# Field interaction on one core: stores of 32 blocks in two slots in place of 16 blocks in four

## The edit

A store takes 32 blocks (128 rows of 64 KB, 8 MB) in place of 16 (32 KB rows, 4 MB), and the ring has two slots in place of four. The output in DRAM has 62 parts in place of 124. The ring's size, the steps and the loads stay as they were.

```diff
-STORE_BLOCKS = 16
+STORE_BLOCKS = 32
...
-    STORE_SLOTS = 4
+    STORE_SLOTS = 2
```

## The computation

```python
xi = x[:, IDX_I, :]                                  # x: (4096, 32, 64) float32
xj = x[:, IDX_J, :]
out = jnp.einsum('bpd,ped->bpe', xi, W) * xj         # W: (496, 64, 64), out: (4096, 496, 64)
```

## The kernel as it stood

| what | value |
|---|---|
| median of 3 runs | 1326.93 us (1326.91 to 1327.14) |
| profiled execution | 1326.91 us, span 1325.1 us |
| TensorE matmul busy | 1162.7 us (88%) |
| VectorE busy | 1181.3 us (89%) |
| DMA moved | 562.40 MB, mean 424 GB/s |
| store queue, share of 16 engines' span | 91.5% |
| load queue, share of 16 engines' span | 7.5% |
| mean granted TensorE clock | 0.962 |

### Its profile

How to read it: one execution, slowest core, us unless ns; L and a number is a source line. 1 busy time by engine, 2 the same in 40 slices (tenths; PEclk the granted TensorE clock), 3 DMA queues, 4 the chain that set the end, 5 groups by cost and what they waited for, 6 DMA issues and landing times.

```text
span 1325.1 us, 9614 instructions
## 1 busy us (share of the span) xinstructions
PE 1162.7 (88%) x4096; PEld 327.4 (25%) x4096; DVE 1181.3 (89%) x1088; POOL 0.2 (0%) x4
## 2 busy tenths in 40 slices
PE   6999989988898798988889979899899998899890
PEld 2222222222222222222222222222222222222220
DVE  5999989989899798998999979899899998899991
POOL 0000000000000000000000000000000000000000
PEclk9999989999999998999999989999999998999995
DMA  9999999999999999999999999999999999999995
GB/s 394 435 428 431 432 425 431 437 423 425 434 433 433 424 428 428 433 432 424 428 432 433 434 424 427 432 431 433 424 426 431 433 434 421 426 437 429 435 432 247
DMA packets 21355, 562.40 MB, mean 424 GB/s; under 512 B 2368, under 2 KB 2368, under 8 KB 3392
## 3 DMA queue, kind: packets, MB, share of 16 engines
q1 hardware_dynamic: 17856, 520.10, 91.5%
q10 hardware_dynamic: 3456, 41.68, 7.5%
HBM read 41.68 MB, written 520.09 MB: 424 GB/s over the span
## 4 chain that ended last, share of the span: by engine, by line
DMA 59%; DVE 35%; issue 3%; PE 1%; DVEq 0%; ACTq 0%
DMA out_laid<-store_ring 59%; DVE store_ring L196 31%; DVE store_ring L192 4%; DMA w_t<-in_w 1%; PE products L225 1%; DVEq L125 0%; ACTq L164 0%
## 5 line engine op out<-in xcount | busy, mean ns | idle before, releaser
L225 PE MATMUL products<-x_t,w_t 64*128 64x512 f32 x4096 | 1162.7, 654 | 130.1 <-DVE store_ring L196 104.8
L196 DVE TENSOR_TENSOR store_ring<-products,x_t 128x1024 f32<-128x1024 f32 x960 | 1096.0, 1216 | 113.5 <-DMA out_laid<-store_ring 98.3
L225 PEld LDWEIGHTS products<-x_t,w_t 64*128 64x128 f32 x4096 | 327.4, 190 | 964.6 <-DVE store_ring L196 865.0
L192 DVE TENSOR_TENSOR store_ring<-products,x_t 64x512 f32<-64x512 f32 x128 | 87.8, 686 | 2.0
L249 POOL MEMSET const-bfloat16-1.0<- 128x1 bf16 x1 | 0.1, 102 | 0.0
L249 POOL MEMSET const-uint8-127<- 128x1 uint8 x1 | 0.1, 102 | 0.0
L249 POOL MEMSET const-float32-0.0<- 128x1 f32 x1 | 0.1, 99 | 0.2 <-issue 0.2
L249 POOL MEMSET const-float32-1.0<- 128x1 f32 x1 | 0.1, 99 | 0.0
## 6 DMA issues: line engine op xcount, KB each, us to landing
out_laid<-store_ring SPq DMA_DIRECT2D x124, 4096.0 KB, 30.3
x_t<-in_x ACTq DMA_DIRECT2D x16, 2048.0 KB, 20.1
w_t<-in_w ACTq DMA_DIRECT2D x8, 992.0 KB, 20.6
```

The source lines that it names most:

```text
L192: last = nc.vector.tensor_tensor(store_ring[half(h), at:at + COLS], products[half(h), slot, h * COLS:(h + 1) * COLS], x_t[half(h), m, :], ...
L196: last = nc.vector.tensor_tensor(store_ring[:, at:at + 2 * COLS].rearrange("p (q b) -> p q b", q=2), products[:, slot, :].rearrange("p (q ...
L225: last = nc.tensor.matmul(products[:, slot, banks[h] * COLS:(banks[h] + 1) * COLS], w_t[half(h), at:at + P], x_t[half(h), sender // 2, :], ...
```

## Expected

The prediction took the DMA engines as the bound, with VectorE close behind. The kernel before, the gaps and the later start summed as 1327 + 43 + 6 = 1376 us, range 1336 to 1412.

## Measured

The kernel now needs 4.4% more time.

The changed kernel takes 1385.92 us (1383.8 to 1388.55) against 1326.93 us: ratio 1.0445, 95% interval 1.0433 to 1.0457, so 59 us slower.

The account below looks back on a forecast made before the run.

Parts of the forecast that it names:

- The bound: From 100 to 1280 us: DMA engines busy throughout at 430 GB/s, VectorE close behind with 19.05 us per new store.
- The gap: At each pair of stores: refill 22.1 us against about 20.7 us of transfer, so 31 x 1.4 = 43 us.
- The bound without any help from loads: Gaps between stores where no load falls in: up to 31 x 2.6 = 80 us.
- Issue and landing: Time around a store's transfer, last product to first bytes and last bytes to landing: up to 3.8 us, taken as 3.
- The start: First store leaves about 9.5 us later, mostly covered by the initial loads: 4 to 8 us more, summed as 6.
- The rival that counted on a cheap hand-over: Issue and landing under 1.5 us, refill hidden behind the store in flight: about 1328 us, no change; chance of same 0.06.

## Afterwards

### Why the prediction was right, and which terms were off

**Main cause.** The DMA engines run dry when the ring's two slots change hands: 22 times over 31 pairs of stores, for 1.8 to 4.2 us each and 61 us together, where they never ran dry in the middle of the kernel before. A freed slot needs some 19 us of VectorE's work plus the time around a store's transfer, from its issue to its first packet and from its last to its landing, and only the transfer of the one other store, 19.4 us, is there to cover that. In a round without loads this leaves a gap of 2.07 us (a round of 40.87 us for two transfers of 19.4 us). Two runs show it from both sides. With stores of 32 KB rows, issued and released two at a time, the kernel took 1384.84 us, as slow as the changed one (1385.92 us). With two slots and 64 KB rows kept but half of each block's columns left out after the first tile, so that a refill is short, it took 1332.97 us.

**The bound was named rightly.** The prediction took the DMA engines as the bound with VectorE close behind, and expected the loss as slack, not as work. The stores' engine time stayed at 1213 us and VectorE's work at 1179.3 us, while its waits for landings rose from 98.3 to 164.3 us and the DMA rate fell from 430 to 407 GB/s.

**The gap was sized too small.** The prediction set it at 1.4 us a pair, 43 us in all, by giving the covering transfer its average share of x loads (20.7 us in place of 19.5). Loads come in only some of the rounds, so an average share of them covers nothing in the others: where none comes, the gap is 2.07 us with refills like the one of that round. Where one comes, it can fill the gap, as from 310 to 398 us (DMA share 1.00), or delay a landing and widen the next gap, as at 685 us (4 us). Together the gaps are 61 us, 2 us a pair. The bound without any help from loads, 2.6 us a pair or 80 us, was too high: the truth lay between the two.

**Issue and landing were sized well, in part by luck.** They were taken as 3 us, from TensorE's 11.0 us wait for the first loads; a store that nothing was queued before took 22.62 us for 19.4 us of transfer, so 3.2 us, and the next of its slot, issued at 949.80 us, 22.68 us. That one shows what is in it. Its engines report from 970.39 us, 20.6 us after the issue, and fifteen of 16 have done so by 971.02; the last comes at 972.48. So about half of the 3.2 us, 1.5 us, is the lag of the last engine, which the wait at the start could not tell. From the issue to the first packet it is 0.8 us (949.80 to 950.60 us). The Trainium skill, "DMA: Bandwidth & Descriptors", section "Specifications", gives about 0.6 us to the first byte for DMAs issued from this queue; the 0.8 us of the trace is near it.

**The start was sized too large.** The later first store was put at 4 to 8 us. The loads of W and x cover more of it: the rate of the first 30 us is 389 GB/s in both kernels, and the next 30 us lose about 2 us. The gap, 43 us for 61, and the start, 6 us for 2, err in opposite directions. Two terms that the prediction left at nothing nearly cancel: the load packets take 108 us of the DMA engines' time in place of 99, and the end gains some 10 us (an estimate from its rates, 365 GB/s in the last 26 us in place of 47 GB/s in the last 16). So 1376 us, with a range of 1336 to 1412, came within 10 us of the measured 1385.92 in part because errors cancelled.

**The rival that counted on a cheap hand-over falls.** The prediction's way to no change needed issue and landing under 1.5 us. They took 3.2 us here, and 2.0 us in the quickest lone store of the chain (21.39 us less 19.4 us).

**It takes both sides.** With late issue alone (two stores leave together, each is released by itself) the kernel took 1330.61 us; with late release alone (each leaves when full, two are released together) 1327.97 us. With late issue the first half is refilled while the second still travels; with late release the first half travels while the second is still filled. Either is worth about half of a 19.4 us transfer, more than the 3.2 us, and the DMA share stayed at 1.00 in both. The same page of the Trainium skill, "DMA: Bandwidth & Descriptors", section "Rules for kernel authors", says to issue a DMA early and to wait for it late, so that its fixed setup cost overlaps; these runs agree, and show that here one of the two nearly suffices.

**The clock is not the cause.** The mean granted TensorE clock fell from 0.962 to 0.919, but TensorE's and VectorE's busy times did not grow, the gap of 2.07 us lies in a stretch at a granted 1.00 (2.4 GHz), and the kernel with half the columns kept its DMA engines full at a granted 0.74.

### What to carry to other kernels

Count a ring by what is still in flight while one slot is refilled, not by its bytes: with two slots the refill plus issue and landing must fit within one transfer, and with VectorE within 3% of the DMA rate it does not. Where the ring can't grow, more and smaller slots buy slack for nothing as long as the transfers run at the same rate; a ring of the same 16 MB kept the DMA engines full at 430 GB/s in four slots. If a coarse transfer is wanted at one end, keep the other end fine.

### What the runs showed of the hardware

A store has landed when the last of the 16 DMA engines is done with it, and one engine falls behind. In the kernel before, the last store's first engine was done at 1308.88 us, fifteen of them by 1316.46, and the last at 1324.66 us, 15.8 us after the first. The rate at the end of that kernel shows it:

```profile
1300.00:1310.00 10.00, 0.00 (x0) 0.00 (x0) 0.00 (x0) 0.00 (x0) 0.50 0.93 403
1310.00:1326.00 16.00, 0.00 (x0) 0.00 (x0) 0.00 (x0) 0.00 (x0) 0.50 0.11 47
```

In the changed kernel the landings of the last store lie only 1.5 us apart. Its trace offers a reason for the lag. Its queue of instruction packets has 32 packets of 16 KB, about one per pair of stores. One of them, at 968.25 us, lies between two packets of the store that was issued at 949.80; these took 3.00 and 2.82 us where most others took about 2.42, and the store landed at 972.48 us although its first engine was done at 970.39. A lone store without such a straggler, from the chain of waits of the changed kernel:

```profile
777.22 21.39 DMA out_laid<-store_ring
...
816.85 28.06 DMA out_laid<-store_ring
```

It took 1.2 us less than the 22.62 us of the store that was issued at 908.93 us. The next store of its slot was issued at 816.85 us, so this round took 39.63 us and not 40.87, and its gap was 0.83 us and not 2.07. With two slots of 16 blocks the queue has 32 such packets too, but twice as many stores, and three stores of one slot in a row, with no loads beside them, fit the same reading:

```profile
614.02 13.65 DMA out_laid<-store_ring
...
636.86 11.14 DMA out_laid<-store_ring
...
657.20 13.04 DMA out_laid<-store_ring
```

An instruction packet falls into the first (624.7 us) and the third (667.2 us), and none into the second, which took 1.9 to 2.5 us less. So part of the 3.2 us, and perhaps more than half of the 2.07 us gap, is probably the fetching of instructions; with four slots the lag is carried along, with two it is waited for at each hand-over. No run took the fetches away, so this part is read from the traces and not shown by an experiment.
